# Filler products for TensorE in a decoder layer: warm-ups, between the halves of the key product, and in the score products for the maxima

**Profile.** The page is one execution under the profiler, slowest core; times in us unless marked ns, Lnnn a source line. Parts: engine busy times, 40 slices in busy tenths (PEclk is TensorE's granted clock), DMA queues, the critical chain, the costliest instruction groups (busy, mean ns, idle before and its releaser), DMA issues.

```text
span 134.7 us, 2924 instructions; the slowest of 8 cores (131.2 to 134.7 us)
## 1 busy us (share of the span) xinstructions
PE 122.9 (91%) x1092; PEld 84.1 (62%) x1092; DVE 93.5 (69%) x225; ACT 78.6 (58%) x165; POOL 35.9 (27%) x43
## 2 busy tenths in 40 slices
PE   5779879999999899689999999999999999999960
PEld 2147568888889798144756644555556875874840
DVE  6272757736589657996899999999698771512771
ACT  3124498271871472333786788777888687982310
POOL 2003049994296435020000023000100042003511
PEclk9999999999999999955899999999999999999997
DMA  2999999940017040340002001000000000000022
GB/s 77 142 342 327 343 323 324 254 101 0 0 23 218 0 117 26 93 117 5 1 0 64 1 6 39 21 0 1 5 2 3 5 1 5 0 0 0 5 78 78
DMA packets 6327, 10.60 MB, mean 79 GB/s; under 512 B 906, under 2 KB 3242, under 8 KB 6314
## 3 DMA queue, kind: packets, MB, share of 16 engines
q1 hardware_dynamic: 6090, 9.90, 25.3%
q0 software_dynamic: 224, 0.52, 1.3%
HBM read 6.68 MB, written 0.52 MB: 54 GB/s over the span
## 4 chain that ended last, share of the span: by engine, by line
PE 75%; DVE 11%; DMA 4%; issue 4%; POOL 2%; ACT 1%; POOLq 0%; SPq 0%
PE ps_exp L484 22%; PE ps_work L484 16%; PE ps_av L484 13%; PE ps_wide L484 9%; PE ps_max L484 9%; DMA qw<-a_wk 4%; PE ps_work L487 4%; DVE mx L1097 4%; DVE kneg L997 1%; PE ps_exp L487 1%; POOL rs L1237 1%; POOL QS L1247 1%; DVE x L1059 1%; DVE k_rest L1085 1%; PE ps_work L660 1%
## 5 line engine op out<-in xcount | busy, mean ns | idle before, releaser
L913 ACT ACTIVATE probs<-ps_exp 128x512 f32<-128x512 f32 x64 | 36.1, 595 | 10.8 <-PE ps_exp L484 10.3
L1097 DVE TENSOR_REDUCE mx<-ps_wide 128x1 f32<-128x512 f32 x43 | 28.3, 684 | 3.1 <-PE ps_wide L484 2.9
L484 PE MATMUL ps_exp<-QS,KS 98*128 98x128 bf16 (+1 forms) x192 | 24.7, 248 | 0.0
L484 PEld LDWEIGHTS ps_exp<-QS,KS 98*128 98x128 bf16 x192 | 14.7, 103 | 11.1 <-issue 5.4
L484 PE MATMUL ps_av<-probs,vX 128*17 128x128 f32 (+1 forms) x384 | 19.2, 319 | 0.0
L484 PE MATMUL ps_wide<-KS,QS 96*128 96x512 bf16 x43 | 16.1, 397 | 0.9 <-DVE mx L1097 0.9
L1097 DVE TENSOR_REDUCE mx<-ps_max 128x1 f32<-128x512 f32 x21 | 14.3, 683 | 0.8 <-PE ps_max L484 0.8
L484 PEld LDWEIGHTS ps_av<-probs,vX 128*17 128x17 f32 x384 | 8.7, 98 | 6.4 <-issue 4.7
L1247 POOL DMA_DIRECT2D QS<-q_part x6 | 3.4, 568 | 28.2 <-ACT q_part L794 28.2
L1237 POOL TENSOR_TENSOR rs<-var,minus_half 128x1 f32<-128x1 f32 (+1 forms) x6 | 3.6, 608 | 25.9 <-DVE var L1048 25.9
L484 PE MATMUL ps_max<-KS,QS 96*128 96x512 bf16 x21 | 8.5, 403 | 0.2 <-DVE mx L1097 0.2
(11 more groups left out here) (208 smaller groups left out, 249.8 us busy)
## 6 DMA issues: line engine op xcount, KB each, us to landing
KS<-k_part SPq DMA_DIRECT2D x6, 256.0 KB, 5.1
k_part<-x_turned SPq DMA_DIRECT2D x2, 256.0 KB, 5.0
qw<-a_wk SPq DMA_DIRECT2D x2, 256.0 KB, 6.2
oN<-c_turned SPq DMA_DIRECT2D x1, 512.0 KB, 8.0
probs<-a_wv SPq DMA_DIRECT2D x1, 512.0 KB, 9.3
qw<-a_wq SPq DMA_DIRECT2D x1, 512.0 KB, 10.1
x_s<-x SPq DMA_DIRECT2D x1, 512.0 KB, 11.3
wo_a<-a_wo SPq DMA_DIRECT2D x1, 512.0 KB, 12.5
```

The source lines that it names most:

```text
L484: return nc.tensor.matmul(dst, lhsT, rhs, start=start, stop=stop, **kw)
L913: nc.scalar.activation(probs[:, k % 8, :], psum.tile(name)[:], ACT.Exp).then_inc(psum.frees(name), 1)
L1097: nc.vector.tensor_reduce(mx[:, u, m:m + 1], psum.tile(name)[:, 0:N], axis=AX.X, op=ALU.max)\
```

**Old kernel.**

| | before |
|---|---|
| time, two runs | 136.78 and 140.48 us |
| the profiled execution | 136.76 us, its slowest core (7) spans 134.7 us |
| spans of cores 0 to 7 | 131.5, 133.6, 134.3, 131.2, 132.9, 131.6, 131.3, 134.7 us |
| mean granted TensorE clock of cores 0 to 7 | 0.963, 0.954, 0.956, 0.966, 0.953, 0.964, 0.967, 0.968 |
| busy on core 7 | TensorE 122.9 us (91%), VectorE 93.5 (69%), ScalarE 78.6 (58%), GpSimd 35.9 (27%) |
| share of the chain that ended last | TensorE 75%, VectorE 11%, DMA 4%, issue 4% |

**Task.**

```python
# 1: linear attention, 8 heads of 64
q, k, v = x @ Wq, x @ Wk, x @ Wv
q = softmax(q, over the 64 of a head) * 64 ** -0.5
k = softmax(k, over the 512 tokens)
context = einsum('bhdn,bhen->bhde', k, v)
x = layernorm(x + einsum('bhde,bhdn->bhen', context, q) @ Wo + bo)
# 2: cross attention, 16 heads of 16
Q, K, V = x @ Wq, ctx @ Wk, ctx @ Wv
x = layernorm(x + softmax(Q @ K.T * 16 ** -0.5) @ V @ Wo + bo)
# 3: low-rank feed-forward
x = layernorm(x + gelu(x @ U1 @ V1 + b1) @ U2 @ V2 + b2)
```

**Modification.**

- 13 warm-up products instead of 10.
- The first of the three products of the first half (high times high) is done for all four key tiles before the other two of tile 0; the sums are the same.
- Four more products on the constant tile behind the first half of the key product, and four behind the second. They write to the first buffer of the `max` rotation, which is not yet in use.
- In the units 0 to 2, each `max` score product is done twice into the same buffer, and the second signals VectorE.

```diff
-WARM_UP = 10
+WARM_UP = 13
+WARM_BETWEEN = 4
+WARM_UNITS = 3
...
-            def warm_up(times):
+            def warm_up(times, ps=tiles[WORK[1]]):
                 for _ in range(times):
-                    mm(tiles[WORK[1]][:], warm[:, 0:P], warm, True, True)
+                    mm(ps[:], warm[:, 0:P], warm, True, True)
...
+            def k_product(j, c, n):
+                wp, xp = PARTS[n]
+                if j == 0:
+                    pe.wait_ge(wk_ready if wp else wk_hi, c + 1)
+                    pe.wait_ge(tok_lo if xp else tok_hi, c + 1)
+                return mm(psum.tile(("ka", j))[:, 0:N], wk_a[:, wp, c, tile(j)], tokT[:, xp, c, :], n == 0 and c == 0,
+                          n == 2 and c == C - 1)
+
             def k_half(j, c):
-                ps = psum.tile(("ka", j))
-                for n, (wp, xp) in enumerate(PARTS):
-                    if j == 0:
-                        pe.wait_ge(wk_ready if wp else wk_hi, c + 1)
-                        pe.wait_ge(tok_lo if xp else tok_hi, c + 1)
-                    last = mm(ps[:, 0:N], wk_a[:, wp, c, tile(j)], tokT[:, xp, c, :], n == 0 and c == 0, n == 2 and c == C - 1)
+                for n in range(1 if c == 0 else 0, len(PARTS)):
+                    last = k_product(j, c, n)
                 return last
 
-
             def ka(j):
-                fresh(("ka", j))
+                if j == 0:
+                    for first in range(J):
+                        fresh(("ka", first))
+                        k_product(first, 0, 0)
                 k_half(j, 0)
+                if j == J - 1:
+                    warm_up(WARM_BETWEEN, tiles[MAX[0]])
 
             def k(j):
                 k_half(j, 1).then_inc(psum.fills(("ka", j)), 1)
+                if j == J - 1:
+                    warm_up(WARM_BETWEEN, tiles[MAX[0]])
...
-                mm(ps[:, 0:N], QS[ch][0:PROD, head, tile(t)], KS[0:PROD, head, :], True, True).then_inc(psum.fills(name), 1)
+                for _ in range(2 if u < WARM_UNITS else 1):
+                    last = mm(ps[:, 0:N], QS[ch][0:PROD, head, tile(t)], KS[0:PROD, head, :], True, True)
+                last.then_inc(psum.fills(name), 1)
```

**Estimate beforehand.** TensorE was taken to set the pace, at the low clock level in two stretches. The sum 136.8 - 2.7 - 1.5 = 132.6 us gave a forecast of 132.7 us, range 130.6 to 135.6 us.

**Outcome.** New time over old: 0.978, so faster.

The change took the kernel from 137.41 us (median of 10 runs) to 134.06 us (median of 11, nearly all between 133.74 and 134.57). The ratio of the comparable runs is 0.978 (95% interval 0.976 to 0.980), so the gain is 3.0 us, and whether it is over 2% stays at the edge of the interval. Between the medians it is 3.4 us and between the profiled executions 2.8 us, where 4.7 us against the median, or 4.1 us against the profiled 136.8 us, had been forecast (132.7 us).

What follows compares the result with a forecast made beforehand.

Steps and rivals of the forecast that it cites:

- second stretch: Score products for the maxima: clock at 0.50 with TensorE busy throughout; mending about 6.5 us at half speed gains about 1.5 us.
- first stretch: Warm-ups and key products up to the context product: slowest core at the low clock level; mending it gains 2.7 us.
- the gap after the warm-ups: Core 7, 5.90 to 7.09 us: key products after it cost 0.49 us each, against 0.28 us on core 0 without it.
- thirteen warm-ups close it: Before the first key product: thirteen at 0.445 us each reach to about 7.2 us; core 7 should gain about 2.5 us.
- the level of the fast ones plus 0.5 us: Slowest core's span: 131.5 us as on core 0, plus 0.5 us for fillers, so 132.0 us, a gain of 2.7 us.
- The four fillers between the halves: Ahead of the key product's second half: four fillers cost 0.9 us, of which 0.5 us on the path of core 0.
- the doubles hold the clock in the second stretch and give 1.5 us: Doubled score products, 0.22 us more each, fill TensorE's idle time and should keep the high level, leaving about 1.5 us.
- The sum behind it: Score products: 6.5 us at half speed shrink by 3.2 us; doubles left and nearly full VectorE leave about 1.5 us.
- doubles on the path: Score products for the maxima: some five doubled products are left on the path and cost 1.1 us.

**Why the kernel became faster, and by less than forecast.**

**The main cause.** TensorE works at 2.4 GHz in two stretches in which it had worked at 1.2 GHz. In the second stretch, behind the first score products of the cross attention, the granted clock was 0.50 for 6.8 us on all eight cores of the profiled execution and is 1.00 now; with the score products doubled and nothing else changed it was 1.00 on all cores too, and with the rest of the change but no doubles it was back at 0.50 for 6.8 to 13.7 us. In the first stretch, the key products of the linear attention took 2.47 / 5 = 0.49 us each on the slowest core, whose weights came late; on the three cores with late weights they take 0.29 us each now. What TensorE did before the clock fell in the second stretch: it had been busy for 2.34 of 4.00 us, while VectorE's maxima, 0.68 us each, held it back. With the doubles it is busy for 3.34 of 4.00 us.

By the page "TensorE: Matmul & The Clock Gate" of the Trainium skill, under "What's actually happening", "the default state is throttled, and activity releases the throttle". The traces agree: score products whose result is never used kept the clock at 1.00 where it had stood at 0.50.

**That the gap after the warm-ups makes the slow cores slow, and that thirteen warm-ups close it,** was right in its effect and wrong in how it comes about. The forecast let thirteen run at the low level to 7.2 us. The clock rises before they end, so they end between 6.0 and 7.2 us, and on the three cores with late weights a gap of 0.28, 0.45 and 1.41 us was left. Their key products ran at the high level all the same. So they did on all cores of all seven profiles with thirteen warm-ups, with gaps of up to 1.74 us, while in the two profiles with ten warm-ups all nine cores with a gap of 0.73 us or more had key products at the low level. The three additional warm-ups carry the clock over the gap rather than close it. With them alone, in the old order of the products, a core that waited 0.9 us for its weights and 0.9 us for the low part of the tokens still took 0.28 us a product.

**That this brings the slowest core to the level of the fast ones plus 0.5 us, a gain of 2.7 us,** was the step that was mis-sized. The stretch ends where TensorE starts the key products of the cross attention on the context (the context's keys). By the forecast that would be at 14.1 + 0.5 = 14.6 us, or 17.65 - 2.7 = 15.0 us on the slowest core; they start at 15.8 to 16.0 us on six of eight cores, the latest at 16.04 us, a gain of 1.6 us over 17.65 us. Five things took the rest:

- The four fillers between the halves cost 0.7 us where 0.5 us had been forecast: of two cores whose weights came alike, one started the second half of the key product at 10.96 us with them and one at 10.27 us without. Without both sets of fillers six of eight cores ended at 129.5 to 130.5 us in the profiled execution, where six of eight end at 131.7 us and more with them.
- On three of the six late cores (1, 6 and 7) the key product, now early, puts VectorE's low part of the context's weights beside GpSimd's low part of the context. It takes 1.25, 1.43 and 1.70 us there and 0.68 us alone, and VectorE's next steps, the key maxima and the last piece of the context that TensorE waits for, come later by as much. On each of the three it ends 0.55 us behind the end of GpSimd's, however early it began, and so it does in nine profiles on all 16 cores on which it began at least 0.18 us ahead of that end. The forecast had looked at TensorE's products and at no work of VectorE that they release. The "GPSIMD Engine Reference" of the Trainium skill, in the table under "Specifications", has the two engines share memory interfaces, with contention for VectorE's instructions with two inputs in SBUF; both subtractions are of that kind, and the trace agrees: 1.25 against 0.68 us.
- The three additional warm-ups, which the forecast put at nothing, lie on the path where the weights come early. On the five such cores the first key product starts at 5.75 to 6.62 us, where it had started at 5.34 to 5.50 us on the four such cores before. On core 7, one of the three above, the weights were taken up at 4.53 us, but the warm-ups ended only at 7.18 us and the key product started at 6.62 us.
- On one of the six (core 4) the weights came later than the warm-ups reach: VectorE took them up at 6.97 us, and the first product started at 7.50 us after an idle time of 1.41 us. Its clock stayed high all the same.
- On two of the six (cores 3 and 5) the context itself arrived late: ScalarE's pass over it started at 12.67 and 13.04 us, where it started at 10.3 to 10.9 us on the others. A faster TensorE only waits longer for it.

**That the doubles hold the clock in the second stretch and give 1.5 us** was right in its mechanism and near in its size: 1.1 us on the slowest core, 83.2 to 82.1 us from the first of the score products for the maxima to the end. The sum behind it was only half right. 6.8 us at half speed are 3.4 us of TensorE, and the forecast took off 1.1 us for doubles on the path and 0.6 us for VectorE. The doubles weren't on the path: with four doubles less, on the one core whose clock stayed high in the profile, that part took 81.8 us, the same. VectorE takes the rest, by an estimate 3.4 - 1.1 = 2.3 us: it is busy 3.96 us of 4.00 once the clock is high. The two errors partly cancelled, and that was luck.

**Whether fewer doubles would do** wasn't asked, and the margin proved thin. With eight of the twelve, the clock fell on seven of eight cores of the profile, for 10.2 us on six of them, and the kernel took 138.2 us where twelve give 134.1 us.

**What the forecast left out, on the other side:** it read one execution, in which the low stretch lasted 6.8 us on every core. In the profiles of kernels without the doubles it lasted 10.2 to 13.7 us on some cores, with 85.6 us and more from the first of those score products to the end, and the time is that of the slowest of eight. Such a stretch was not seen in the profile of the kernel before. But three of its ten runs took 140.4 to 140.9 us, while all runs with the change stayed within 134.6 us but for the one with the clock held near 0.8 on a die. The ratio leaves the three out, so 3.0 us is the gain over the better runs of the kernel before. On the two chips of the experiments, runs of the kernel before at 140.3 to 141.6 us had one or two cores at 138.2 to 139.6 us with a mean granted clock of 0.922 to 0.946. That fits the long stretch, and no trace of them shows where the clock was lost.

**The two parts together.** Without the doubles, but with the rest of the change, four runs took 135.8 to 138.1 us (median 137.8 against 139.1 us for the kernel before on that chip). The doubles alone took 136.6 against 137.8 us and more, in one run. Each alone gains 1.2 to 1.3 us, both together 3.0 us. The two delays fall on different cores, and the time follows the slowest, so that mending one leaves the other to set it; but with one and four runs, the sum of the two parts and the whole are not told apart with certainty.

**Left open:** how much of the first stretch is due to the new order of the key products. It was not run by itself. With 13 warm-ups alone the context's keys started at 13.96 to 15.27 us, no later than with the whole change, so nothing here shows a gain from it; but that run had a single core with late weights.

**What to carry to other kernels.**

Where another engine holds TensorE back, ask what its clock does there and what the next stretch, in which TensorE is the limit, pays for it: useless products in the idle time cost nothing here (81.8 us for the rest of the kernel with twelve, and with eight on the core that kept its clock), but they had to cover the whole stretch: with eight of twelve the gain was gone. Place fillers where TensorE waits anyway, behind the second half here, and not where it has its data: the set between the halves cost the typical core about 1 us (median span 131.3 us with it, 130.4 us without). Warm-ups need not reach the data, but on cores whose data come early every additional one can delay the first real product. On eight cores look at the slowest and at the spread, since transfers arrive at other times on each (VectorE took up the same piece of the weights at 4.5 to 7.0 us in one execution); and when an engine gets faster, check which two-input operations of VectorE and GpSimd it puts side by side.

**What the runs showed of the hardware that was not expected.**

- The clock's fall is not the same event on all cores of one execution. With eight doubles, TensorE was busy for 2.71 of 4.00 us on core 0 and kept 1.00, and for 2.77 of 4.00 us on core 2 and fell to 0.50 for 10.2 us.
- A VectorE subtraction that begins while one of GpSimd runs is recorded as a longer instruction, up to 1.80 us for 0.68 us, not as idle time. In 16 cases of nine profiles it ended 0.55 us behind the end of GpSimd's, whether it had begun 0.03 or 1.11 us behind GpSimd's start; in a seventeenth it began 0.10 us ahead of GpSimd's end and took 0.68 us, as alone.
- Thirteen warm-ups kept the high level over an idle time of 1.74 us ahead of the key products, where ten did not over one of 0.73 us.
- On core 7 before the change the granted clock reads 1.00 from the start, though the first products took the 0.445 us of the low level; the length of equal products told it.
